# An attention and mixture-of-experts kernel: another path for the last chunk's residual and statistics, other orders in the tail, and more idle products

## What was changed

- In the last chunk the sums are gated in two halves. TensorE adds the residual: a product of the identity with the rows that already hold bias and input opens each half of the accumulation (`last_residuals`), and the output product is added to it (`last_sums_out`). VectorE takes the statistics from the PSUM banks, and ScalarE copies the rows and the turned rows out of PSUM.
- In all chunks the logits are centred with the mean before they are scaled (`centre_logits`); in the last chunk that stands between the two steps of the reciprocal root. `shares` writes the reciprocal of the sum and has two operations fewer.
- ScalarE takes the turned rows of tiles 18 and 19 out of PSUM in place of VectorE, and GELU of tile 17 comes behind the last chunk's rows and tanh. ScalarE no longer stages tile 21 ahead of GELU 20; staging waits for the schedule behind all of that.
- TensorE takes the residual, output product and turning of the last chunk ahead of `up(16)`, and turns tile 20 behind `down(17)`. VectorE takes the turned rows 21 and 22 before it finishes tile 20, and in the loop from 21 on takes turned rows before it adds b1.
- The last tile's bias and GELU are done by ScalarE straight from PSUM in four quarters, and its second product starts by quarters.
- Idle products on TensorE: three before the first queries are turned, three behind them, two and four behind the first two units of scores, and sixteen before `down(20)`.
- The token numbers are copied by GpSimd before the wait for the slots. One projection job of the first part moves from unit 4 to unit 5.

The diff, cut to its core. The chunks before the last only get the call of `centre_logits()` ahead of `logits()`.

```diff
@@ -34,7 +34,7 @@
 SUMS_AT = 131
-FIRST_AT = ({"x1t": 1, "qk0": 3, "qk1": 4, "gdot": 8, "k0": 16, "k1": 17, "v": 18, "gt": ("block", 3), "q0": 24, "q1": ("block", 4)},
+FIRST_AT = ({"x1t": 1, "qk0": 3, "qk1": 5, "gdot": 8, "k0": 16, "k1": 17, "v": 18, "gt": ("block", 3), "q0": 24, "q1": ("block", 4)},
             {"x1t": 33, "qk0": 36, "qk1": ("block", 6), "gdot": 40, "k0": 48, "k1": 49, "v": 50, "gt": 52,
...
@@ -46,6 +46,7 @@
 SIGMOID_AFTER = 9
+LAST_TURNS = (8, 13)
 EARLY_TILES = 13
...
@@ -132,9 +133,9 @@
         at_unit["up", tile] = u + 4
-    for tile in (IN_LOOP, IN_LOOP + 1):
-        at_unit["turn", tile] = expert_units[-1] + 8 * (tile - IN_LOOP + 1)
-    for i, kind in enumerate(POST_AT):
+    for i, tile in enumerate((IN_LOOP, IN_LOOP + 1)):
+        at_unit["turn", tile] = expert_units[-1] + LAST_TURNS[i]
+    for i, kind in enumerate(("logits", "rank")):
         at_unit[kind, NCH - 1] = UNITS + i
...
@@ -157,6 +158,10 @@
+        def last_bank(t):
+            return (misc, acc)[t // 2][:, t % 2 * D:(t % 2 + 1) * D]
...
@@ -520,10 +534,10 @@
             def store_rows(c):
-                pool.wait_ge(row_ready, c + 1)
                 pool.tensor_copy(rows[:, :, TOKEN:RW].bitcast(I32).rearrange("p t a -> p (t a)"),
                 pool.wait_ge(tok_copied, c + 1)
+                pool.wait_ge(row_ready, c + 1)
                 for t in range(TPC):
...
@@ -659,31 +673,54 @@
+            def take_turned_early(x):
+                act.wait_ge(turned, x - IN_LOOP - 1)
+                act.wait_ge(up_done, x - IN_LOOP - 1)
+                act.activation(ftt[:, x % 2, :], psum[:, x % 2, 0:P], ACT.Copy).then_inc(early_taken, 1)
+            def gelu_of_last(x):
+                act.wait_ge(up_done, x - IN_LOOP + 1)
+                act.wait_ge(down_done, x - IN_LOOP - 1)
+                for f in range(FC):
+                    act.activation(fg[:, x % 2, f * P:(f + 1) * P], psum[:, 2 + x % 2, f * P:(f + 1) * P],
+                                   ACT.Gelu_apprx_tanh, bias=fb1[:, x % WORK_BUFS, f:f + 1]).then_inc(last_gelu, 1)
             act.activation(warm[:], iota_p[:], ACT.Gelu_apprx_tanh)
+            for half, bank in enumerate((misc, acc)):
+                act.wait_ge(last_stats, half + 1)
+                act.activation(rows[:, 2 * half:2 * half + 2, D:2 * D], bank[:, 0:2 * D].rearrange("p (t d) -> p t d", t=2),
+                               ACT.Copy).then_inc(last_residual, 1)
+            act.wait_ge(last_turned, 1)
+            act.activation(tt[:], psum[:, 5, :], ACT.Copy).then_inc(last_tt, 1)
             gelu_from_bank(IN_LOOP)
+            take_turned_early(IN_LOOP + 2)
             stage_late(IN_LOOP + 2)
-            gelu_from_bank(IN_LOOP + 1)
-            stage_late(IN_LOOP + 3)
-            act.wait_ge(mean_ready, NCH)
+            act.wait_ge(mean_ready, 1)
             for t in range(TPC):
             route_sigmoids(NCH - 1)
+            gelu_from_bank(IN_LOOP + 1)
+            take_turned_early(IN_LOOP + 3)
+            stage_late(IN_LOOP + 3)
             for x in range(IN_LOOP + 2, FULL):
                 gelu_from_bank(x)
-                if x + 2 == FULL:
-                    act.wait_ge(sched_ready, 3)
-                stage_late(x + 2)
-            for x in range(FULL, NT):
+                if x + 2 < FULL:
+                    stage_late(x + 2)
+            act.wait_ge(sched_ready, 3)
+            stage_late(FULL)
+            stage_late(FULL + 1)
+            for x in range(FULL, NT - 1):
                 gelu_tile(x)
                     stage_late(x + 2)
+            gelu_of_last(NT - 1)
...
@@ -696,14 +733,15 @@
-            def rsqrt(y, a, t, u):
+            def rsqrt(y, a, t, u, between=None):
+                if between is not None:
+                    between()
                 link(dve.scalar_tensor_tensor(t, y, CUBIC, y, ALU.mult, ALU.mult))
...
@@ -955,7 +996,12 @@
                 dve.wait_ge(acc_free, i + 1)
-                if i == chunk_blocks[s][-1]:
+                if i == BLOCKS - 1:
+                    for half in (slice(0, CH // 2), slice(CH // 2, CH)):
+                        dve.tensor_tensor(sums[:, half], sums[:, half], gt[:, s % Q_SLOTS, half],
+                                          ALU.mult).then_inc(last_sums, 1)
+                elif i == chunk_blocks[s][-1]:
...
@@ -967,43 +1013,62 @@
                     dve.wait_ge(loaded_w, 16 * 3)
-                    link(dve.tensor_tensor(x2, tokens(c, c + 1), bo[:].unsqueeze(1).to_broadcast([P, TPC, D]), ALU.add))
+                    sums = dve.tensor_tensor(x2, tokens(c, c + 1), bo[:].unsqueeze(1).to_broadcast([P, TPC, D]), ALU.add)
+                    if c == NCH - 1:
+                        sums.then_inc(bias_added, 1)
+                    else:
+                        link(sums)
                 def residual():
-                    if c < NCH - 1:
-                        add_bias()
+                    add_bias()
                     full("wo", c)
+                def last_moments():
+                    for t in range(TPC):
+                        if t % 2 == 0:
+                            dve.wait_ge(last_out, 1 + t // 2)
+                        last = dve.bn_stats(st[:, OUT_ROWS + t, :], last_bank(t))
+                        if t % 2 == 1:
+                            last.then_inc(last_stats, 1)
+                    dve.wait_ge(last_stats, 2)
+                    sum_moments(OUT_ROWS, OUT_ROWS + TPC)
-                def offsets():
+                def centre_logits():
+                    full("logits", c)
+                    dve.tensor_tensor(lg[:], misc[:, 0:TPC * E].rearrange("p (t e) -> p t e", e=E), lg_off[:],
+                                      ALU.subtract).then_inc(misc_free, 1)
+                def offsets(between=None):
                     at = slice(OUT_ROWS, OUT_ROWS + TPC)
-                    dve.tensor_scalar(mv[:, at, 0], mv[:, at, 0], 0.5, None, ALU.mult)
+                    link(dve.tensor_scalar(mv[:, at, 0], mv[:, at, 0], 0.5, None, ALU.mult))
+                    dve.tensor_tensor(lg_off[:], mv[:, at, 0:1].to_broadcast([P, TPC, E]),
+                                      sw_sum[:].unsqueeze(1).to_broadcast([P, TPC, E]), ALU.mult)
                     variance(OUT_ROWS, OUT_ROWS + TPC)
                     link(dve.tensor_scalar(var_eps[:, 0, at], var4[:, at], LN_EPS, None, ALU.add))
-                    rsqrt(rs[:, 0, at], var_eps[:, 0, at], nt_a[:, 0:TPC], nt_b[:, 0:TPC])
+                    rsqrt(rs[:, 0, at], var_eps[:, 0, at], nt_a[:, 0:TPC], nt_b[:, 0:TPC], between)
+                def row_shifts():
+                    at = slice(OUT_ROWS, OUT_ROWS + TPC)
                     dve.scalar_tensor_tensor(mean_rs[:], mv[:, at, 0], -1.0, rs[:, 0, at], ALU.mult,
                                              ALU.mult).then_inc(mean_ready, 1)
-                    dve.wait_ge(mean_ready, c + 1)
-                    link(dve.tensor_tensor(lg_off[:], mean_rs[:].unsqueeze(2).to_broadcast([P, TPC, E]),
-                                           sw_sum[:].unsqueeze(1).to_broadcast([P, TPC, E]), ALU.mult))
-                    link(dve.tensor_tensor(lg_off[:], lg_off[:], swb[:].unsqueeze(1).to_broadcast([P, TPC, E]), ALU.add))
                 def logits():
-                    full("logits", c)
-                    dve.tensor_tensor(lg[:], misc[:, 0:TPC * E].rearrange("p (t e) -> p t e", e=E),
-                                      rs[:, 0, OUT_ROWS:OUT_ROWS + TPC].unsqueeze(2).to_broadcast([P, TPC, E]),
-                                      ALU.mult).then_inc(misc_free, 1)
                     dve.wait_ge(misc_free, misc_no["logits", c] + 1)
-                    link(dve.tensor_tensor(lg[:], lg[:], lg_off[:], ALU.add))
+                    link(dve.tensor_tensor(lg[:], lg[:],
+                                           rs[:, 0, OUT_ROWS:OUT_ROWS + TPC].unsqueeze(2).to_broadcast([P, TPC, E]),
+                                           ALU.mult))
+                    link(dve.tensor_tensor(lg[:], lg[:], swb[:].unsqueeze(1).to_broadcast([P, TPC, E]), ALU.add))
                     link(dve.tensor_reduce(lmax[:], lg[:], AX.X, ALU.max))
...
@@ -1030,9 +1095,7 @@
                     link(dve.tensor_reduce(esum[:], ex[:], AX.X, ALU.add))
-                    dve.tensor_reduce(lmax[:], ex[:], AX.X, ALU.max)
-                    link(dve.reciprocal(esum[:], esum[:]))
-                    dve.tensor_tensor(rows[:, :, PROB:TOKEN], lmax[:].unsqueeze(2), esum[:].unsqueeze(2), ALU.mult)
+                    dve.reciprocal(rows[:, :, PROB], esum[:])
...
@@ -1402,31 +1470,30 @@
-            residual()
-            turned_rows()
-            take_turned(IN_LOOP + 2)
-            offsets()
+            last_moments()
+            offsets(centre_logits)
+            row_shifts()
             logits()
             ranks()
-            take_turned(IN_LOOP + 3)
             finish_tile(IN_LOOP)
             dve.sem_inc(sched_ready, 1)
-            for x in range(IN_LOOP + 2, FULL):
```

(92 more changed lines are left out.)

## The computation

```python
x_norm = _layernorm(x, gamma, beta)
q, k, v = heads(x_norm @ w_q), heads(x_norm @ w_k), heads(x @ w_v)
q = _l2_normalize(q); k = _l2_normalize(k)
align = einsum('bhqd,bhkd->bhqk', q, k)
resonance = 0.5 + 0.5 * tanh((align - 0.27) * 15.0)
modulation = resonance * gate_q[..., :, None] * gate_k[..., None, :]
attn = einsum('bhqk,bhkd->bhqd', modulation, v) -> (B, T, 128) @ w_o + b_o
...
x = x + attn(_layernorm(x))
t = _layernorm(x)
logits = t @ switch_w + switch_b
prob = max(softmax(logits)); route = argmax(logits)
x = x + prob * (gelu(t @ w1[route] + b1[route]) @ w2[route] + b2[route])
```

## The kernel as it stood

| | before |
|---|---|
| median of three runs | 1049.81 us |
| lowest, highest | 1049.07, 1051.08 us |
| the profiled execution's own time | 1050.68 us |
| its span in the trace | 1048.9 us |
| ScalarE busy in the span | 982.1 us (94%) |
| TensorE busy in the span | 938.4 us (89%) |
| VectorE busy in the span | 402.5 us (38%) |
| GpSimd busy in the span | 101.2 us (10%) |
| mean granted TensorE clock, share of full speed | 0.986 |

### Its profile

One profiled execution on the slowest core, in us unless ns is written; L12 is line 12 of the kernel. 1 busy time (PEld: TensorE's weight loads), 2 busy tenths in 40 slices (PEclk: granted clock), 3 DMA queues, 4 the chain that ended last, 5 costly groups with the idle time before them and its releaser, 6 DMA issues.

```text
span 1048.9 us, 19126 instructions
## 1 busy us (share of the span) xinstructions
PE 938.4 (89%) x7585; PEld 312.4 (30%) x7585; DVE 402.5 (38%) x1269; ACT 982.1 (94%) x809; POOL 101.2 (10%) x145
## 2 busy tenths in 40 slices
PE   7899999898899989998899988899999989999595
PEld 6222222222222212221222222133222222233595
DVE  7565353532334205330433223123521234232664
ACT  2899999999999999999999999999999999999574
POOL 2000000001010000100010000202021100312333
PEclk9899999999999999999999999999999999999888
DMA  5300000000000000000200000200000000900121
GB/s 129 66 2 1 1 1 1 2 1 22 1 21 1 1 1 2 21 1 1 86 22 1 2 1 6 57 9 19 7 29 6 6 1 1 253 22 6 50 74 34
DMA packets 30937, 25.31 MB, mean 24 GB/s; under 512 B 8169, under 2 KB 28270, under 8 KB 30848
## 3 DMA queue, kind: packets, MB, share of 16 engines
q1 hardware_dynamic: 27632, 17.62, 6.4%
q0 software_dynamic: 2784, 6.33, 1.8%
q10 hardware_dynamic: 432, 0.13, 0.0%
HBM read 12.33 MB, written 12.20 MB: 23 GB/s over the span
## 4 chain that ended last, share of the span: by engine, by line
ACT 37%; issue 28%; PE 27%; DVE 6%; POOL 0%; ACTq 0%; DVEq 0%; POOLq 0%
ACT ring L616 36%; PE psum L1639 13%; PE psum L1621 5%; PE psum L1695 2%; PE psum L1704 2%; DVE ft L955 1%; ACT work L627 1%; PE psum L1445 1%; PE psum L1595 0%; PE psum L1457 0%; PE psum L1483 0%; DVE work L762 0%; PE psum L1491 0%; PE psum L1557 0%; PE psum L1585 0%
## 5 line engine op out<-in xcount | busy, mean ns | idle before, releaser
L616 ACT ACTIVATE ring<-psum 128x1536 f32<-128x1536 f32 (+1 forms) x683 | 926.7, 1615 | 12.4 <-PE psum L1621 12.3
L1639 PE MATMUL psum<-ring,vw 128*32 128x512 f32 x4096 | 547.0, 606 | 20.9 <-DVE ft L955 15.6
L1621 PE MATMUL psum<-qm,kw 32*128 32x512 f16 x2048 | 267.3, 385 | 60.3 <-ACT ring L616 57.6
L1621 PEld LDWEIGHTS psum<-qm,kw 32*128 32x128 f16 x2048 | 66.4, 91 | 515.8 <-ACT ring L616 492.9
L1639 PEld LDWEIGHTS psum<-ring,vw 128*32 128x32 f32 x4096 | 81.7, 108 | 139.7 <-issue 131.1
L955 DVE SCALAR_TENSOR_TENSOR ft<-psum,own_rows,ft 128x512 f32<-128x512 f32 x40 | 30.0, 751 | 166.9 <-PE psum L1639 166.8
L517 POOL DMA_INDIRECT out_dram<-fo,fr x39 | 38.0, 975 | 289.4 <-DVE fo L1122 275.9
L524 POOL COPY rows<-tok_i 128x4 int32<-128x4 int32 x8 | 1.5, 192 | 632.9 <-DVE slot_i L1046 632.9
L1109 DVE COPY work<-psum 128x128 f32<-128x128 f32 x18 | 5.2, 292 | 83.5 <-PE psum L1589 83.4
L1129 DVE TENSOR_TENSOR work<-psum,work 128x512 f32<-128x512 f32 x16 | 11.1, 692 | 58.8 <-PE psum L1595 58.8
L528 POOL DMA_INDIRECT slot_rows<-rows,slot_i x32 | 31.9, 996 | 9.8 <-issue 7.3
(11 more groups left out here) (208 smaller groups left out, 661.5 us busy)
## 6 DMA issues: line engine op xcount, KB each, us to landing
slot_rows<-pad_rows SPq DMA_DIRECT2D x8, 645.0 KB, 9.5
fr<-slot_rows SPq DMA_DIRECT2D x39, 129.0 KB, 2.1
xres<-in_L_attn_x_dram SPq DMA_DIRECT2D x8, 256.0 KB, 4.6
experts<-in_L_ffn_w_dram SPq DMA_DIRECT2D x8, 256.0 KB, 3.2
kw<-in_L_ffn_w_dram SPq DMA_DIRECT2D x8, 256.0 KB, 4.0
out_dram<-fo,fr POOLq DMA_INDIRECT x39, 2.3
experts<-in_L_ffn_b_dram SPq DMA_DIRECT2D x32, 0.5 KB, 2.6
experts<-in_L_ffn_b_dram SPq DMA_DIRECT2D x8, 64.0 KB, 3.2
```

Of the source, the lines that this page charges most:

```text
L616: act.activation(ring[:, r0:r0 + n, :], psum[:, b0:b0 + n, :], ACT.Sigmoid, scale=SHARP / SPLIT ** 2, bias=-SHARP * THRESHOLD).then_inc(si ...
L1621: last = pe.matmul(psum[:, u % BUFS * UNIT + t % UNIT, :], kw[rows_j, at:at + P], qm[rows_j, s % Q_SLOTS, g, :], start=True, stop=True, ti ...
L1639: last = pe.matmul(acc[QR * j:QR * (j + 1), :], vw[:, at:at + QR], ring[:, slot_of[q * HG + j], :], start=(q in block_of), stop=(q + 1 in ...
```

## On the chip

Change in run time: -0.36%.

| | before | after |
|---|---|---|
| median (runs) | 1049.78 us (6) | 1046.19 us (6) |
| lowest, highest | 1049.07, 1051.89 us | 1044.01, 1047.35 us |
| ratio after to before, 95% interval | | 0.9964 [0.9952, 0.9976] |
| the profiled execution's own time | 1050.68 us | 1046.65 us |
| its span in the trace | 1048.9 us | 1044.9 us |

The change is faster by 3.6 us (0.3%), where 9.1 us were forecast. In the two profiled executions it is 4.0 us. The place to cut them is the start of the last group of sigmoids, where the attention stage ends: 966.90 us before, 969.63 us after. **The attention stage became 2.7 us longer, and the tail behind it 6.7 us shorter** (82.0 to 75.3 us).

What follows compares the result with a forecast made beforehand. ScalarE's sigmoids were taken to bound the attention stage, a VectorE and TensorE chain the tail. Terms 1.4 + 1.4 + 2 + 1 + 1 + 1.1 + 1.2 = 9.1 us gave 1040.7 us, 8 in 10 between 1036.5 and 1045.5.

Steps and rivals of the forecast that it cites:

- there the change adds little but idle products: Attention stage, bounded by ScalarE's sigmoids: the change was said to add little there but idle products.
- Nine more idle products there may keep it up: Start, 28 to 32 us, clock at 0.50: nine more idle products may give up to 3 us; 1.2 us counted.
- The slots: Last chunk in the tail: less VectorE work and gating by halves make the slots ready some 1.4 us earlier.
- The wait for the logits: Last chunk: about 1.2 us returns as this wait, the path now running over two ScalarE copies and up(16).
- Slots to schedule: Tail, 2.9 us from slots to schedule start: tile 20 turned earlier and one copy less, 1.5 us expected; minus 1.4.
- The path is row load, turn, copy; minus another 2 us: After the schedule, up to up(21): with down(20) done earlier only this path remains, 2 us less.
- The low clock of the tail: Clock at 0.50 from 997 to 1001 us: sixteen idle products shorten the hole before it; 1 us of a possible 3.
- The tile loop: Tail's tiles: taking turned rows before b1 saves some 0.06 us a tile, 1 us in all.
- The last tile: End of the tail: bias and the GELU of 0.63 us by quarters, minus 1.1 us.

## Looking back

### Why the prediction was wrong

The forecast was 1040.7 us (1036.5 to 1045.5), 9.1 us faster; measured were 1046.19 us, 3.6 us faster. The direction held, and the tail gave 6.7 of the 7.9 us counted for it. The sum missed mainly in the part of the kernel to which it gave idle products and little else.

- **The step that failed: "there the change adds little but idle products", said of the attention stage.** By the traces it became 2.7 us longer (the last sigmoids start at 966.90 us before and 969.63 us after), where it was counted 1.2 us shorter. That is 3.9 us of the 5.1 us between the forecast gain and the 4.0 us of the traces. This is the main cause of the measured outcome: a tail 6.7 us shorter, and a stage that gives 2.7 us of it back. With all that was found against the stage taken away (the logits of the first seven chunks as before, idle products in two waits of TensorE, the job that turns tile 17 at its old place) the kernel took 1040.36 us, and the stage was 5.35 us shorter, 0.7 us of it by an earlier start.
- **Centring in every chunk, +1.6 us.** The chunks before the last look nearly untouched, as they only got one call more and another offset. But the call makes one more dependent VectorE operation ahead of a tanh that stands in the queue of ScalarE, the engine that bounds the stage: seven times 0.22 us. With the logits formed as before in those seven chunks alone, the steps vanish and the kernel took 1043.05 us; 1.6 us of that gain are the steps. Another 0.5 us came from the job that turns tile 17, which now stands ahead of the last scores.
- **"Nine more idle products there may keep it up", 1.2 us: the clock was kept up, and little of the gain is in the time.** The trace has 1.9 us by the tenth group of sigmoids and a clock of 1.00 from 28 to 32 us. Yet the same idle products alone in the kernel before gave 0.5 us, with an interval of the ratio that holds one (0.9985 to 1.0004). Two things were seen that explain it, and how much each does is open. The profiled execution of the kernel before had a long low clock at the start: in the trace of the same kernel with two much later waits filled, and its start left alone, it took 15.9 us from the first to the tenth group for 17.2, and 15.5 us with the idle products at the start. And the clock fell to 0.50 (1.2 GHz) behind later waits of TensorE.
- **The clock in the stage, 2.5 us, in no term of the sum.** After the change it fell behind two waits of TensorE. With both filled by six idle products the changed kernel took 1042.96 us; the same filling of the kernel before gave 1049.70 us, nothing. The Trainium skill says in "TensorE: Matmul & The Clock Gate" (Part 1: The HAM clock gate) that the window in which the chip looks at TensorE's activity runs freely and isn't reset by a kernel. The traces agree so far: a wait of 1.71 us at the same place in the work was followed by half speed at 184 us in after and by full speed at 186 us in before; a wait of 1.42 us near 524 us was followed by full speed before and by half speed in the changed kernel with the logits as before. That the phase alone decides between them was not tried.
- **The slots: right sign, too small.** The last chunk's work up to the slots became 2.45 us shorter, where 1.4 was counted. The wait for the logits, put at 1.2 us, was 0.51 us; that is 0.7 of the 1.05 us.
- **Slots to schedule: right size.** The stretch became 1.50 us shorter for 1.4. The sum put that down to the order of the work alone; but in the kernel before the clock was at 0.50 in this stretch too, from about 983 to 986 us, so that the first product of tile 19, behind which tile 20 was turned (and not behind that of tile 18), took 2.08 us before and 1.13 us after. How the gain is split between the two was not tried.
- **"The path is row load, turn, copy; minus another 2 us": missed, 0.23 us.** That path does not begin with the schedule. It begins with the slots: GpSimd issues four row stores, the last starts 4.8 us behind the slots and lands 3.56 us later, and only then may the loads go. The schedule now ends 1.1 us earlier and the load of tile 21 goes out 0.2 us later. Behind it the first product of tile 21 also waits until tile 22 is turned, whose load takes 2.34 us and goes out 1.1 us behind that of tile 21. The changed kernel's own trace is the worst of five with its tail (one of them without the sixteen idle products): over the five the load went out 3.2 to 4.3 us behind the start of the last store, and the stretch gained 0.2 to 1.5 us. The Trainium skill, "DMA: Bandwidth & Descriptors" (Anatomy of one DMA — SWDGE (gpsimd) path), puts about 2 us of fixed cost on a transfer of that path, most of it the receipt for the last byte. The scattered store, which GpSimd issues, took more here, 3.56 us.
- **The low clock of the tail: 1.5 us for 1.** 1.06 us came up to the first product of tile 23, and 0.47 us more up to that of tile 24, since before the clock was low from 993 to about 1003.5 us. Without the sixteen idle products the kernel took 1045.98 us, the same. By the traces the way from the first product of tile 21 to that of tile 24 took 7.88 us before, 6.95 us in the changed kernel without the sixteen products and 6.35 us with them. So the reordering does at least part of it; what the products add is too small for the medians to show.
- **The tile loop: 0.6 us for 1.** Over the fourteen tiles from 24 to 38 it is 0.60 us, 0.04 us a tile where 0.06 was counted. The fifteenth tile's 0.47 us is the low clock's.
- **The last tile: 0.42 us for 1.1.** The quarters work (bias and GELU 1.14 us, second product overlapped), but the last scatter, ready at 1035.09 us, stands in GpSimd's queue behind that of tile 37, which starts at 1034.99 us and takes 0.97 us. It starts 1.17 us after it is ready, for 0.80 us before, so the queue explains 0.4 of the missing 0.7 us.

What stays open is why the clock falls behind a given wait in one execution and not in another, and how often it does so in the kernel before: its profiled execution shows no fall in the stage behind the start, while its trace with the two waits filled shows one near 610 us. Of the tail's parts only the sixteen products were taken out alone; the sizes of the others are read from traces.

### What to carry to other kernels

Before a stage is called untouched, follow each shared helper that the diff edits to the queue of the engine that bounds that stage: one dependent operation more in front of its consumer there cost its full length each of the seven times here, although no row lists it as a wait. When a gain moves all later work in time, look at TensorE's other waits too, with the spans and clocks of all executions, as idle products at one place may only move the fall of the clock to another; and a gain read against one profiled execution can be that execution's bad luck, as 1.3 of the 1.9 us at the start may be. And when a chain is shortened, name the second chain that ends at the same wait, here slots, stores and load beside the schedule, before the gain is put into the sum.

### What the runs showed of the hardware

In a stage where TensorE is busy for some nine tenths of the time, the granted clock fell after waits of TensorE of 1.71, 1.64 and 1.42 us, and after one of 0.69 us that followed one of 0.95 us. Behind waits of 1.71, 1.42 and 0.69 us at the same places in the work it also held, in other executions and variants. Each fall cost ScalarE 0.4 to 1.6 us through the scores it waits for. The load behind four scattered row stores went out 3.2 to 4.3 us behind the start of the last one, in kernels whose tails differ in nothing else than sixteen idle products. Executions of one kernel spread accordingly: spans from 1045.3 us at a mean clock of 0.992 to 1049.3 us at 0.985 in the kernel before with the start's idle products alone, and from 1042.2 us at 0.994 to 1045.6 us at 0.990 in the changed kernel. By these spreads three or four runs of such a kernel may, as an estimate, put its median off by 1 us or more, which is as much as the parts of this change are worth.
